# Two Fourier layers on 8 cores: the planes that feed the column products are laid out channel by channel

### What does this kernel compute?

```python
# layer 0: 16 x 16 modes
x_ft_trunc = rfftn(gn(x), axes=(-3, -2))[..., :16, :16, :]
out_ft[..., :16, :16, :] = einsum("bxyi,xyio->bxyo", x_ft_trunc, conv)
x = x + irfftn(out_ft) + gn(x) @ skip_kernel + skip_bias
# layer 1: 32 x 32 modes, two blocks of them
a = rfft2(transpose(gn(x)))[:, :, :32, :32]
out = irfft2(blocks(a * fw1, a * fw2))      # channels mixed at every mode
x = x + relu(transpose(out) @ W + b + out)
```

### What was edited?

A plane row held 64 channels side by side, so that the 128 stationary values of one channel lay 64 elements (128 bytes) apart. Now each channel's 128 values are adjacent, in `D1` and in `D0`. `D0` and `D1` overlapped before; each now has a region of its own, 4 KB more per partition in all. The scratch that DMA descriptors may use is set to 8 KB. For `D0` a channel has 96 rows, and its stationary operand reads on into the next channel's; the result's rows behind 96 are not evicted. The evictions that write the planes (L1004, L1086, and L972, L1055 for `D0`) and the copies (`copy_again`, L1058) keep their number and sizes, and now write elements that lie apart.

```diff
-PLANES = (ROWS_1 + P) * C // 2
+PLANES_1 = P * C // 2
+PLANES_0 = (ROWS_0 * C + P - ROWS_0) // 2
+PLANES = PLANES_1 + PLANES_0
...
-    D1 = planes[:, 0:P, :]
-    D0 = planes[:, ROWS_1:ROWS_1 + P, :]
+    D1 = planes[0]
+    flat_D0 = planes[1]
+    D0 = flat_D0[:, 0:ROWS_0 * C].rearrange("p (c k) -> p k c", k=ROWS_0)
...
-            nc.gpsimd.memset(D0[:, ROWS_0:, :], 0.0).then_inc(pad_cleared, 1)
+            nc.gpsimd.memset(flat_D0[:, ROWS_0 * C:], 0.0).then_inc(pad_cleared, 1)
...
-                        nc.vector.tensor_copy(D0[:, again * 2 * K0:(again + 1) * 2 * K0, :], D0[:, 0:2 * K0, :]
-                                              ).then_inc(planes_0_again, 1)
+                        nc.vector.tensor_copy(D0[:, again * 2 * K0:(again + 1) * 2 * K0, :].rearrange("p k c -> p c k"),
+                                              D0[:, 0:2 * K0, :].rearrange("p k c -> p c k")).then_inc(planes_0_again, 1)
...
-                    last = nc.tensor.matmul(columns_bank(n)[:, c, :], D0[:, :, g * GC + c], w["waves_w0"][:, b * W0:(b + 1) * W0],
+                    last = nc.tensor.matmul(columns_bank(n)[:, c, :], flat_D0[:, (g * GC + c) * ROWS_0:(g * GC + c) * ROWS_0 + P], w["waves_w0"][:, b * W0:(b + 1) * W0],
...
-    D1 = planes[:, 0:P, :]
+    D1 = planes[0]
...
-        planes = shared[:, 0:PLANES].bitcast(F16).rearrange("p (k c) -> p k c", c=C)
+        planes = (shared[:, 0:PLANES_1].bitcast(F16).rearrange("p (c k) -> p k c", k=P),
+                  shared[:, PLANES_1:PLANES].bitcast(F16))
...
-    nc = bacc.Bacc("TRN2", target_bir_lowering=False, num_devices=CORES)
+    nc = bacc.Bacc("TRN2", target_bir_lowering=False, num_devices=CORES, dynamic_dma_scratch_size=8192)
```

More of the change, by code:

```diff
@@ L866, in mix @@
         RUNS = [sum(len(runs(i)) for i in range(g)) for g in range(len(GROUPS) + 1)]
-        PLANES_0 = 3
+        TURN_PLANES_0 = 3
         FIRST_COLUMNS = {4: range(GROUPS_0)}
@@ L967, in _ @@
                 units = units_at(step)
-                if step == PLANES_0:
+                if step == TURN_PLANES_0:
                     for b in range(4):
```

### What does the profiler show before the change?

The page is one execution under the profiler, slowest core; times in us unless marked ns, Lnnn a source line. Parts: engine busy times, 40 slices in busy tenths (PEclk is TensorE's granted clock), DMA queues, the critical chain, the costliest instruction groups (busy, mean ns, idle before and its releaser), DMA issues. The chain is left out here.

```text
span 463.1 us, 8228 instructions; the slowest of 8 cores (449.4 to 463.1 us)
## 1 busy us (share of the span) xinstructions
PE 399.0 (86%) x3199; PEld 220.1 (48%) x3199; DVE 302.4 (65%) x501; ACT 212.0 (46%) x486; POOL 52.8 (11%) x69
## 2 busy tenths in 40 slices
PE   2457799989698998999989999999998996899992
PEld 1234458433427323454534533444333335898971
DVE  1266886268849765766756865667656565687784
ACT  2274675333525553554535553645544454554310
POOL 8011330020103000000000000000300000033320
PEclk9979999978766688888888999999999998899998
DMA  7999920799836499678887898788988870157778
GB/s 182 289 333 309 316 74 3 202 310 331 281 97 178 132 271 273 208 229 299 232 266 273 254 307 276 248 259 284 289 267 271 276 270 1 38 207 301 288 298 326
DMA packets 33351, 110.52 MB, mean 239 GB/s; under 512 B 3664, under 2 KB 6320, under 8 KB 33312
## 3 DMA queue, kind: packets, MB, share of 16 engines
q1 hardware_dynamic: 32752, 109.46, 72.8%
q0 software_dynamic: 560, 0.53, 0.6%
HBM read 93.20 MB, written 16.78 MB: 237 GB/s over the span
## 5 line engine op out<-in xcount | busy, mean ns | idle before, releaser
L1134 PE MATMUL ps_mix<-ring,shared 128*8 128x512 f32 x496 | 98.1, 644 | 9.3 <-DMA ring<-in_fw 7.5
L1027 DVE TENSOR_TENSOR ps_mix<-ps_mix,c_mask 128x512 f32<-128x512 f32 x64 | 44.5, 696 | 30.9 <-PE ps_mix L1134 30.7
L1022 DVE TENSOR_TENSOR x_turned<-ps_turn,x_turned 128x512 f16<-128x512 f32 x56 | 38.7, 692 | 39.6 <-ACT x_turned L953 39.6
L217 DVE TENSOR_TENSOR parts<-image,parts 128x1024 f16<-128x1024 f32 (+3 forms) x36 | 38.4, 1115 | 31.2 <-ACT parts L179 31.2
L1158 PE MATMUL ps_y<-x_turned,apply 128*128 128x512 f16 x192 | 56.2, 405 | 2.2 <-ACT image L963 2.1
L259 PE MATMUL row_ps<-parts,c_rows_dft 128*64 128x512 f16 (+3 forms) x264 | 29.9, 358 | 27.9 <-DVE parts L217 27.9
L179 ACT ACTIVATE parts<-image 128x1024 f16<-128x1024 f32 (+3 forms) x44 | 33.6, 814 | 33.9 <-DMA image<-in_x 30.0
L963 ACT ACTIVATE image<-ps_y 128x512 f32<-128x512 f32 x64 | 38.2, 596 | 19.4 <-PE ps_y L1146 19.3
L987 ACT ACTIVATE modes<-ps_T 64x32 f32<-64x32 f32 x128 | 24.2, 189 | 49.8 <-PE ps_T L1164 48.1
L1032 DVE TENSOR_REDUCE picked<-ps_mix 128x128 f32<-128x512 f32 x64 | 44.3, 692 | 2.2
L1367 PE MATMUL ps_wave_col<-c_waves_w,shared 128*128 128x96 f16 (+2 forms) x384 | 37.6, 254 | 1.9 <-PEq L78 1.9
(11 more groups left out here) (177 smaller groups left out, 577.6 us busy)
## 6 DMA issues: line engine op xcount, KB each, us to landing
ring<-in_fw SPq DMA_DIRECT2D x124, 512.0 KB, 5.7
out_y<-image SPq DMA_DIRECT2D x14, 1024.0 KB, 4.9
image<-in_x SPq DMA_DIRECT2D x12, 1024.0 KB, 24.8
shared<-in_conv SPq DMA_DIRECT2D x12, 512.0 KB, 9.2
ring<-in_conv SPq DMA_DIRECT2D x4, 512.0 KB, 9.0
shared<-in_fw SPq DMA_DIRECT2D x4, 512.0 KB, 9.2
image<-in_x SPq DMA_DIRECT2D x6, 256.0 KB, 12.4
image<-in_x SPq DMA_DIRECT2D x2, 768.0 KB, 24.1
```

Source lines behind the costliest of these rows:

```text
L217: nc.vector.tensor_tensor(v[:, :, C:2 * C], quad(t, i), v[:, :, 0:C], ALU.subtract).then_inc(low, 1)
L1022: nc.vector.tensor_tensor(part_of(u, 1), turned_of(u), part_of(u, 0), ALU.subtract).then_inc(turn_split, 1)
L1027: nc.vector.tensor_tensor(ps_mix[n % 2][:, :, :], ps_mix[n % 2][:, :, :], w["mask"][:, :].unsqueeze(2).to_broadcast([P, 4, 2 * C]), ALU.mu ...
L1134: last = nc.tensor.matmul(ps_mix[n % 2][32 * j:32 * j + 8, :, :].rearrange("p e o -> p (e o)"), mixed_in[:, x % 2, x // 2, y:y + 4, :].rea ...
```

### How fast was the old version?

| | |
|---|---|
| time, median of 3 (lowest to highest) | 459.51 us (457.31 to 466.85) |
| span of the profiled execution, slowest core | 463.1 us |
| PE busy | 399.0 us (86%) |
| PE weight load busy | 220.1 us (48%) |
| DVE / ACT / POOL busy | 302.4 / 212.0 / 52.8 us |
| column products, `mix` (L1110) | 256, from 144.6 to 323.9 us |
| column products, `waves` (L1367) | 384, from 387.6 to 445.7 us |
| stretch 250 to 395 us | PE 134.5 of 145 us busy, DMA share 0.78, 247 GB/s |
| HBM read / written | 93.20 / 16.78 MB |

### Did it help?

Run time went up by 1.7%.

The changed kernel takes 466.43 us (median of 4, 463.7 to 469.75); the kernel before, timed beside it, 459.87 us. The ratio is 1.0168, interval 1.0103 to 1.0232: slower by 6.6 us, where 11 us of gain were forecast. That it is slower is clear; whether it is by more than 2% is not.

What follows compares the result with a forecast made beforehand. The prediction took TensorE's column products, held by strided weight loads, to pace the last stage, with stores the next bound. First fill 2.5 + stores 6.5 + layer 0 3 - copies 1 = 11 us saved: 448.5 us, range 441 to 456.

Steps and rivals of the forecast that it cites:

- The step that failed: Evictions that fill the planes: element counts stay, so no added time was counted for them.
- the copies of `D0`: Two copies of D0, 1.30 us together, may double, on the path once: plus 1 us.
- The rival that was named: Memory shared by 8 cores binds stores and stream; only first fill pays, copies and evictions eat it: 458 us; within 2%, 0.34.
- what bounds the column product: Column products on TensorE: strided weight load, not moving width, sets the time; about 45 ns each, saving some 42 ns.
- the last stage: Layer 1's `waves`: 384 products free 16 us of TensorE, of which 9 us show, 2.5 in first fill, 6.5 after.
- first fill: Start of the last stage: falls from 11.8 us to VectorE's need, about 9 us, saving 2.5 us.
- the stores: Last stage after the first fill: 16.78 MB at 314 GB/s become the bound, 62 us to 55 to 56, saving 6.5.
- Layer 0's products: Layer 0: 256 products could free 11 us, but the weight stream fills 80 to 90% of DMA; 3 us counted.

### Why was the prediction wrong?

The prediction was 448.5 us, range 441 to 456; 466.43 us were measured, 1.0168 (1.0103 to 1.0232) of the kernel before. It was wrong in sign, by one term of its sum.

- **The step that failed** is "the evictions into the planes write apart but keep their element counts", priced at zero, with 1 us more for the copies of `D0`. The evictions are priced by where consecutive elements land, not by their count. A ScalarE eviction of 128x512 into `D0` took 3.1 us instead of 0.60, one of 128x256 into `D1` 1.48 us instead of 0.38; VectorE 2.72 instead of 0.69 and 1.48 instead of 0.42; GpSimd's copy 1.53 instead of 0.40. The hand-over of `D0` (from layer 1's first mixing product to layer 0's first column product) grew from 10.9 to 20.9 us, and that of the last group of `D1` (from the last mixing product to the first column product of `waves`) from 6.9 to 12.6 us, both on the path: 15.7 us where 1 was counted. The copies of `D0`, the only ones that were feared, kept 0.69 us each, since they walk 32 adjacent rows at a time.
- **This is the main cause, shown by a run.** With the new layout kept and only the order turned in which the evictions and copies walk, so that up to four adjacent rows are written one after another, the kernel took 449.67 us, by the ratio 0.9713 (0.9547 to 0.988) of the kernel before; the two hand-overs fell to 10.9 and 7.8 us, and `waves` kept its gain. With both layouts put back and everything else of the change kept it took 461.28 us, ratio 0.9985 (0.9926 to 1.0044).
- **Each plane's layout, by stages** (against the kernel with both put back; "stream" is the stretch between the two hand-overs). `D1`'s alone: stream +6.6 us, hand-over +6.8, `waves` -10.4: +3.0 us in all. `D0`'s alone: hand-over +10.0, stream -6.3, the two later stretches +1.0: +4.7 us. Both lost by this sum, but the streams of the cores of one execution differ by up to 8 us, so that the 3 us of `D1`'s are not clear of the spread.
- **The rival that was named came nearer.** It let the slow copies and evictions take the gain back, at 458 us, but counted only 1 to 2 us for them, and held stores and stream to be bound by memory already. The last stage gained 11.0 us all the same; the evictions took more than that.
- **Right: what bounds the column product.** The strided weight load was said to set the 86 ns, and 45 ns were forecast as half of the old time. With adjacent values the load's record fell from 209 to 102 ns and a product takes 46 ns at 104 columns and 26 ns at 56. That the first is what was forecast is luck: what sets the time now is the width, and not half of the load.
- **Right within 2 us: the last stage.** 9 us less were forecast, 11.0 came (9.8 on the slowest core). Its first fill fell by 2.2 us, where 2.5 were forecast. VectorE became its pace (18.0 of 18.9 us busy), and the stores, which were to cap it at 314 GB/s, ran at 343 GB/s for one stretch and at 300 on average from the first unit on (16.78 MB in 56.1 us); only the drain behind the last addition shows the cap, 10.6 us instead of 6.6.
- **Layer 0's products, 3 us:** hidden in the changed kernel by the slow evictions of `D1` (the stream is 1.2 us longer than before). With the order turned the stream is 3.2 us shorter than before, which is the size forecast. How much of the 6.3 us that the stream wins with `D0`'s layout alone is quicker products, and how much is weights that had landed in the ring during the stall, was not separated.

With the order turned, what `D1`'s writes still cost goes by the 16-byte piece, eight float16 values counted from the plane's start. The eight writes of four rows that stay within one piece of each channel took 439 to 461 ns on ScalarE (381 with both layouts put back) and 440 to 479 on VectorE (424); the six that cross into a second piece took 740 to 887 and 737 to 790 ns. All of them start at an odd row, so the odd start is not what makes the slow ones slow. A write of a single row (64 elements) took 457 ns on ScalarE, as much as one of four rows within a piece. Two adjacent rows across a boundary (31 and 32) took 914 to 930 ns, against 912 in the changed kernel: nothing was won there.

The Trainium skill, "Advanced Engine Details and Errata", section "SBUF Cachelines", gives lines of 16 bytes and asks for at least two hits on a line. The trace agrees on the 16 bytes: the step from some 450 to some 750 ns comes where a run crosses such a boundary. Two hits did not bring back the full rate: two adjacent rows within a piece took 455 ns on ScalarE, against 277 with channels side by side, so the measurement decides. The Trainium skill, "Vector Engine (DVE) Microarchitecture Reference", section "Measured stream behaviour on trn2", says of VectorE that a port keeps its full rate only while consecutive elements come in runs of at least two adjacent 4-byte words from an 8-byte boundary, with free hops between such runs. The trace agrees for `D0`, whose runs of four float16 elements are one such 8-byte piece and cost 0.69 us as before. For `D1` no run of four starts on an 8-byte boundary, and those within a 16-byte piece still took 0.44 to 0.48 us against 0.42. The page measures 1.71 to 2.51 ns per element where 4-byte writes hop at every element; single float16 elements here took 5.3 ns (2.72 us / 512), so the measurement decides the price.

No run moved `D1`'s rows so that none of them crosses a boundary; what that would save is open.

### What carries over to other kernels?

A layout has two sides: before turning one for its reader, price its writers by the 16-byte pieces that they touch one after another, not by their element count. If the reader needs the turned layout, turn the order in which the writers walk as well: reads from PSUM could lie apart for nothing, and runs of up to four took the kernel from 1.017 to 0.971 of the kernel before. Eight slow evictions at one hand-over cost 10 us here, nearly all that 384 quicker products earned (11 us).

### What did the runs show of the hardware?

- A stationary operand of 128x128 float16 whose values lie 128 bytes apart held a column product at 86 ns at 56 as at 104 columns; with adjacent values it takes 46 ns at 104 and 26 ns at 56 columns.
- Writing single float16 elements 192 or 256 bytes apart cost ScalarE 6.1 ns an element (3.12 us / 512), VectorE 5.3 (2.72 / 512) and GpSimd's copy, apart on both sides, 6.0 (1.53 us / 256); in runs of four that start at a multiple of four, ScalarE and VectorE were at their adjacent time (0.60 and 0.69 us for 512).
- One, two or four adjacent float16 values within a 16-byte piece, in each of 64 channels 256 bytes apart, took ScalarE 439 to 546 ns; four that cross into a second piece took 740 to 887 ns, two that cross 914 to 1094 ns. VectorE showed the same two levels (440 to 480 ns; 737 to 962 ns).
- ScalarE and VectorE read float32 from PSUM 256 or 512 bytes apart at their adjacent time (0.60 and 0.69 us for 512 elements into `D0`).
- In the last stage a core's DMA engines moved 343 GB/s over 17.5 us, above the 314 taken before as the bound.
